# Expert results added in place in DRAM by accumulating scatters, with one copy to the output

## What was changed

The residual is stored to the first 2976 rows of one table, `acc_d`, and the row numbers of a token's two results now both point to the token's own row there. Each scatter adds to the table, and waits ahead of its issue until the scatter of the tile before it has landed. The three tables' loads, the additions on VectorE and the four stores are gone; one transfer from DRAM to DRAM, written as 496 pieces of 4,608 bytes, takes the table to the output. GpSimd waits once for the stores of the residual before the first scatter.

```diff
...
 W_COLS = 2 * FF + FF // 128 * D + D
 SPARE = NTILE - SLOTS // 128 + 1
 XS_ROWS = E * REGION + SPARE * 128
-Y_ROWS = SLOTS + (E + SPARE) * 128
-
-
-LP, CJ = 124, 6
-NP_ = B * S // (LP * CJ)
+ACC_ROWS = B * S + (E + SPARE) * 128
+
+
+OUT_P = 496
+assert B * S % OUT_P == 0 and OUT_P % 16 == 0
 ROUTE = 28
 ROUTE_SEL = 17
...
     txt_d = dram("txt_d", [B * S_TXT, D])
     img_d = dram("img_d", [B * N_PATCH, D])
     ord_d = dram("ord_d", [B, S_TXT])
-    r_d = dram("r_d", [B * S, D])
     xs_d = dram("xs_d", [XS_ROWS, ROW])
-    y_d = dram("y_d", [Y_ROWS, D])
+    acc_d = dram("acc_d", [ACC_ROWS, D])
     ctx = ExitStack()
     with ctx:
...
         hidT = sb("hidT", [128, 2, FF])
         y_raw = sb("y_raw", [128, 2, D])
         y_row = sb("y_row", [128, 2, D])
-        last_r, last_ya = sb("last_r", [LP, NP_, CJ, D]), sb("last_ya", [LP, NP_, CJ, D])
-        last_yb = sb("last_yb", [LP, 2, CJ, D])
         experts_w = sb("experts_w", [128, E, W_COLS])
         moe_scope.close()
...
             r_ready r_stored route gap_ready ex_ready k2_placed0 k2_placed1 k2_placed2 pos_ready rows_copied scattered counts_done tables
             tables_ready tails_stored0 tails_stored1 spare_stored zero_rows_ready attn_end moe_ones
             xt_loaded0 xt_loaded1 xt_loaded2 xt_loaded3 xT_done xT_ready up_done0 up_done1 w1_copied0 w1_copied1 w2_copied hid_ready0 hid_ready1
-            down_done y_biased y_ready y_stored0 y_stored1
-            r_loaded0 r_loaded1 r_loaded2 r_loaded3 ya_loaded0 ya_loaded1 ya_loaded2 ya_loaded3 yb_loaded0 yb_loaded1
-            last_chain last_out out_stored apart""".split()}
+            down_done y_biased y_ready y_stored0 y_stored1 out_stored apart""".split()}
         for e in range(E):
             s[f"expert_loaded{e}"] = sem(f"expert_loaded{e}")
         for k in range(4):
...
                 if b.has_b:
                     g = b.i - 1
                     sp.wait_ge(s["r_ready"], (g + 1) * G)
-                    sp.dma_start(r_d.rearrange("(b s) d -> s b d", s=S)[:, bass.ds(g * G, G), :], h_keep[0:S, :, :]).then_inc(s["r_stored"], 16)
+                    sp.dma_start(acc_d[0:B * S].rearrange("(b s) d -> s b d", s=S)[:, bass.ds(g * G, G), :], h_keep[0:S, :, :]).then_inc(s["r_stored"], 16)
             attn_bodies(sp, body)
...
                     sp.dma_start(to, of).then_inc(s[f"expert_loaded{e}"], 16)
             for e in range(2):
                 load_expert(e)
-
-            def pieces(a, k):
-                return a.rearrange("(p j) d -> p j d", p=LP)[:, k * CJ:(k + 1) * CJ, :]
             sp.wait_ge(s["scattered"], 16 * TOPK * B)
             for k in range(2):
...
                 if isinstance(i, int) and 3 + 4 * i + p < E:
                     load_expert(3 + 4 * i + p)
             expert_steps(sp, load_ahead)
-            for k in range(NP_):
-                sp.dma_start(last_r[:, k], pieces(r_d, k)).then_inc(s[f"r_loaded{k}"], 16)
-
             sp.wait_ge(s["y_stored0"], 16 * (NTILE // 2))
             sp.wait_ge(s["y_stored1"], 16 * (NTILE // 2))
-            for k in range(NP_):
-                sp.dma_start(last_ya[:, k], pieces(y_d[0:B * S, :], k)).then_inc(s[f"ya_loaded{k}"], 16)
-                at_least(sp, s["last_out"], k - 1)
-                sp.dma_start(last_yb[:, k % 2], pieces(y_d[B * S:SLOTS, :], k)).then_inc(s[f"yb_loaded{k % 2}"], 16)
-            for k in range(NP_):
-                sp.wait_ge(s["last_out"], k + 1)
-                sp.dma_start(pieces(out.rearrange("b s d -> (b s) d"), k), last_ya[:, k]).then_inc(s["out_stored"], 16)
-            sp.wait_ge(s["out_stored"], 16 * NP_)
+            sp.dma_start(out.rearrange("b s d -> (b s) d").rearrange("(p j) d -> p (j d)", p=OUT_P),
+                         acc_d[0:B * S].rearrange("(p j) d -> p (j d)", p=OUT_P)).then_inc(s["out_stored"], 16)
+            sp.wait_ge(s["out_stored"], 16)
...
                              ident[0:N_PATCH, 0:N_PATCH].unsqueeze(1).broadcast_to([N_PATCH, 128 // N_PATCH, N_PATCH])).then_inc(s["img_sel_ready"], 1)
             link(pool.memset(zero_rows[:], 0.0))
-            link(pool.iota(zero_rows[:, :, D:D + 1].bitcast(I32), pattern=[[128, max(E, SPARE)], [0, 1]], base=SLOTS + E * 128, channel_multiplier=1))
+            link(pool.iota(zero_rows[:, :, D:D + 1].bitcast(I32), pattern=[[128, max(E, SPARE)], [0, 1]], base=B * S + E * 128, channel_multiplier=1))
             pool.dma_start(xs_d[E * REGION:XS_ROWS, :].rearrange("(j p) w -> p j w", p=128), zero_rows[:, 0:SPARE, :]).then_inc(s["spare_stored"], 16)
             link(pool.memset(ones_first[:], 1.0))
             link(pool.affine_select(out=ones_first[:], in_=ones_first[:], compare_op=ALU.is_ge, fill=0.0, base=S - 1,
...
             pool.wait_ge(s["spare_stored"], 16)
-            pool.iota(zero_rows[:, :, D:D + 1].bitcast(I32), pattern=[[128, max(E, SPARE)], [0, 1]], base=SLOTS, channel_multiplier=1).then_inc(s["zero_rows_ready"], 1)
+            pool.iota(zero_rows[:, :, D:D + 1].bitcast(I32), pattern=[[128, max(E, SPARE)], [0, 1]], base=B * S, channel_multiplier=1).then_inc(s["zero_rows_ready"], 1)
...
                                     pattern=[[0, SL]], channel_multiplier=-1))
             link(pool.memset(neg_half[:], -0.5))
             link(pool.iota(from_end[:], pattern=[[-1, E]], base=E, channel_multiplier=0, allow_small_or_imprecise_dtypes=True))
-            link(pool.iota(dest0[:], pattern=[[B * S, TOPK], [S, G]], base=0, channel_multiplier=1, allow_small_or_imprecise_dtypes=True))
+            link(pool.iota(dest0[:], pattern=[[0, TOPK], [S, G]], base=0, channel_multiplier=1, allow_small_or_imprecise_dtypes=True))
             link(pool.iota(tt_["t"][:], pattern=[[1, NTILE]], base=0, channel_multiplier=0, allow_small_or_imprecise_dtypes=True))
             link(pool.memset(runsum[:], 0.0))
             link(pool.tensor_copy(nT[HALF:HALF + 1, 1, :].bitcast(F32R).rearrange("p (a b) -> p a b", b=128),
...
             def scatter_rows(i, p):
                 if (at := xtile_at(i, p, 1)) is not None:
                     tile, place = at
+                    at_least(pool, s[f"y_stored{p % 2}"], (i * 2 + p // 2) * 16)
                     wait_apart(pool, s["y_ready"], tile + 1)
-                    pool.indirect_dma_start(out=y_d, out_offset=bass.IndirectOffsetOnAxis(ap=xt[:, place, D:D + 1].bitcast(I32), axis=0),
-                                            in_=y_row[:, place % 2, :], in_offset=None).then_inc(s[f"y_stored{place % 2}"], 16)
+                    pool.indirect_dma_start(out=acc_d, out_offset=bass.IndirectOffsetOnAxis(ap=xt[:, place, D:D + 1].bitcast(I32), axis=0),
+                                            in_=y_row[:, place % 2, :], in_offset=None, compute_op=ALU.add).then_inc(s[f"y_stored{place % 2}"], 16)
+            pool.wait_ge(s["r_stored"], 16 * NG)
             expert_steps(pool, scatter_rows)
...
             expert_steps(dve, expert)
-            for k in range(NP_):
-                dve.wait_ge(s[f"r_loaded{k}"], 16)
-                dve.wait_ge(s[f"ya_loaded{k}"], 16)
-                dve.tensor_tensor(last_ya[:, k], last_ya[:, k], last_r[:, k], ALU.add).then_inc(s["last_chain"], 1)
-                dve.wait_ge(s["last_chain"], k + 1)
-                dve.wait_ge(s[f"yb_loaded{k % 2}"], 16 * (k // 2 + 1))
-                dve.tensor_tensor(last_ya[:, k], last_ya[:, k], last_yb[:, k % 2], ALU.add).then_inc(s["last_out"], 1)
-
-
         @block.tensor
```

## What the kernel has to compute

```python
h2 = layernorm(r) * ln2_g + ln2_b
p = softmax(h2 @ gate_w + gate_b)              # 8 experts, the best 2 are kept
out = r + sum(p_e * (gelu(h2 @ w1[e] + b1[e]) @ w2[e] + b2[e]) for e in best_2)
```

## Baseline

| what | value |
|---|---|
| time, median of 3 (lowest to highest) | 1374.71 us (1373.34 to 1376.85) |
| span of the profiled execution | 1358.6 us |
| time of that execution itself | not listed apart from the three above |
| busy PE / VectorE / ScalarE / GpSimd | 83% / 56% / 38% / 35% |
| granted TensorE clock, 1060 to 1270 us | 1.00 of full speed |
| TensorE busy, 1060 to 1200 us | 139.20 of 140.00 us |
| mean busy share of the 16 DMA engines, 1284 us to the end | 0.25, moving 103 GB/s |
| the same, 985 to 1013 us (expert weights are loaded) | 0.92, moving 231 GB/s |

### Its profile

How to read it: one execution, slowest core, us unless ns; L and a number is a source line. 1 busy time by engine, 2 the same in 40 slices (tenths; PEclk the granted TensorE clock), 3 DMA queues, 4 the chain that set the end, 5 groups by cost and what they waited for, 6 DMA issues and landing times.

```text
span 1358.6 us, 24107 instructions
## 1 busy us (share of the span) xinstructions
PE 1124.4 (83%) x7685; PEld 1010.1 (74%) x7685; DVE 757.8 (56%) x2073; ACT 518.1 (38%) x1099; POOL 475.8 (35%) x482
## 2 busy tenths in 40 slices
PE   1777999998998998999999998969258999999500
PEld 1656997986986986987987986848158999999500
DVE  4286546657667576565666646674424555555311
ACT  0433555444454454453454444423022333333100
POOL 5460224327337346346336327345311111111100
PEclk9877999998999898896996989976579999999855
DMA  8401000000000000000000000000285111111222
GB/s 179 93 23 49 3 9 1 1 18 18 1 18 19 1 18 18 0 18 18 0 18 18 0 10 18 1 9 18 55 205 144 39 41 41 41 40 39 91 104 101
DMA packets 63200, 52.19 MB, mean 38 GB/s; under 512 B 28879, under 2 KB 57028, under 8 KB 63125
## 3 DMA queue, kind: packets, MB, share of 16 engines
q1 hardware_dynamic: 42259, 35.90, 9.6%
q0 software_dynamic: 11024, 12.83, 3.6%
q10 hardware_dynamic: 9842, 2.57, 1.1%
HBM read 32.69 MB, written 18.48 MB: 38 GB/s over the span
## 4 chain that ended last, share of the span: by engine, by line
PE 40%; issue 17%; POOL 12%; DMA 8%; DVE 3%; ACT 1%; SPq 1%; POOLq 0%; DVEq 0%
PE bank L1557 10%; PE bank L1569 7%; PE bank L1505 5%; POOL score L736 5%; POOL xs_d L746 4%; DMA last_yb<-y_d 3%; PE bank L1525 3%; PE bank L1377 3%; PE bank L1492 3%; PE bank L1423 2%; DMA r_d<-h_keep 2%; PE bank L1414 2%; POOL k2bd L762 2%; DMA y_d<-y_row,xt 2%; PE bank L1528 1%
## 5 line engine op out<-in xcount | busy, mean ns | idle before, releaser
L736 POOL TENSOR_TENSOR score<-score,smax 96x384 f32<-96x384 f32 x192 | 158.2, 827 | 198.4 <-DVE smax L1176 196.7
L1505 PE MATMUL bank<-v,eT 96*96 96x65 f32 (+1 forms) x1536 | 169.4, 251 | 0.0
L1505 PEld LDWEIGHTS bank<-v,eT 96*96 96x96 f32 x1536 | 162.9, 181 | 0.9
L1557 PE MATMUL bank<-xT,w_now 96*128 96x128 f32 (+1 forms) x1296 | 156.0, 277 | 3.2 <-DVE w_now L478 1.8
L1557 PEld LDWEIGHTS bank<-xT,w_now 96*128 96x128 f32 (+1 forms) x1296 | 154.2, 193 | 3.9 <-DVE xT L1267 3.9
L923 ACT COPY eT<-bank 96x384 f32<-96x384 f32 x192 | 91.0, 474 | 169.0 <-PE bank L1492 166.8
L796 POOL DMA_INDIRECT y_d<-y_row,xt x54 | 51.7, 957 | 240.7 <-DVE y_row L1290 240.7
L1492 PEld LDWEIGHTS bank<-ident,score 96*96 96x96 f32 x768 | 82.5, 135 | 69.9 <-ACT score L927 47.4
L1492 PE MATMUL bank<-ident,score 96*96 96x96 f32 x768 | 105.6, 264 | 25.8 <-ACT score L927 25.5
L1569 PE MATMUL bank<-w_now,hidT 128*128 128x192 f32 x648 | 115.5, 329 | 0.0
L927 ACT ACTIVATE score<-score 96x384 f32<-96x384 f32 x192 | 100.2, 522 | 26.8 <-POOL score L736 26.5
(11 more groups left out here) (239 smaller groups left out, 2121.4 us busy)
## 6 DMA issues: line engine op xcount, KB each, us to landing
experts_w<-in_L_ffn_w SPq DMA_DIRECT2D x16, 576.0 KB
xt<-xs_d SPq DMA_DIRECT2D x54, 97.0 KB, 1.9
r_d<-h_keep SPq DMA_DIRECT2D x8, 279.0 KB
last_r<-r_d SPq DMA_DIRECT2D x4, 558.0 KB
last_ya<-y_d SPq DMA_DIRECT2D x4, 558.0 KB
last_yb<-y_d SPq DMA_DIRECT2D x4, 558.0 KB
out<-last_ya SPq DMA_DIRECT2D x4, 558.0 KB
txt_d<-txt_h SPq DMA_DIRECT2D x22, 84.0 KB, 1.7
```

The costliest lines, as they stand in the source:

```text
L736: pool.tensor_tensor(score[:, at], score[:, at], smax[:, at].unsqueeze(2).broadcast_to([SL, UH, SL]), ALU.subtract).then_inc(s["shifted"], 1)
L1505: ins = pe.matmul(z_bank[k % 2][0:SL, h * w:(h + 1) * w], eT[:, k % 2, h * SL:(h + 1) * SL], v[:, g, u * UH + h, :], start=True, stop=True)
L1557: ins = pe.matmul(banks[2 + h][:, j * 128:(j + 1) * 128], w1_now[0:HALF + c, p % 2, c, first:first + 128], xT[0:HALF + c, p % 2, c, :], st ...
```

## Expected

The end was taken as bound by transfers, the expert stage by TensorE with hardly any slack. 1374.7 us, less 64 saved at the end, plus 34 lost in the stage, gave 1345 us, range 1312 to 1394.

## Timing with the edit

Change in run time: -2.6%.

The changed kernel takes 1332.91 us (median of 4 runs, 1321.33 to 1337.65) against 1374.03 us for the kernel before (4 runs). The ratio is 0.9736, with a 95% interval of 0.9677 to 0.9795: 2.6% faster. The profiled execution took 1333.97 us with a span of 1332.1 us.

What follows compares the result with a forecast made beforehand.

Steps and rivals of the forecast that it cites:

- The end saves 64 us: From the last scatter to the end: 79 us of twelve chained transfers shrink to some 15 us, 64 us saved.
- The adding scatter lands 0.9 us later: Expert stage: reading the destination as well adds an estimated 0.9 us to the plain scatter's 2.3 us.
- Whatever it takes longer lengthens each step nearly one for one: Expert stage: scatter time beyond 2.3 us delays the next tile's load and transpose, less 0.1 to 0.2 us.
- the sum: Whole kernel: 1374.7 - 64 + 34 = 1345 us, the 34 being 45 tiles at 0.75 us in the expert stage.
- The stage gives 34 us back: Expert stage: some 45 tiles at 0.75 us each cost 34 us; the first eight wait for weights.
- The new wait of each scatter for the one before it costs little: Expert stage: issue 0.95 and landing 2.3 us fit a 4.85 us step with over a microsecond to spare.
- The way to the other side: Expert stage: adding takes 2.2 us more per scatter, steps grow 2 us, 90 us return, kernel 1400 us; slower 0.22.

## Looking back

### Why the prediction was nearly right, and where its steps were not

The forecast was 1345 us with 1312 to 1394 as range, and faster; measured were 1332.91 us, 41.1 less than before, where 30 less were forecast. The main cause of the outcome: the end of the kernel, from the last scatter on, fell from 80.3 to 13.1 us, and the expert stage gave 29.3 us of those 67.2 back, 25.2 of them because of the change. The attention part, which the change does not touch, ended 9.9 us later in the profile of the changed kernel.

- *The end saves 64 us, since twelve transfers in a chain on a quarter of the DMA engines become one on all of them.* Right, and measured at 67.2; the copy landed in 9.1 us where 12 had been put. Runs split the saving. With only the layout of the old end changed from 124 to 96 partitions, the DMA share there rose from 0.25 to 0.93 and the end took 27.9 us: 52.4 us come from the spread over the engines. With the changed kernel's copy made in four transfers of 124 separate pieces each, the share fell to 0.23 and the end grew from 13.1 to 28.8 us. The fusing of the additions into the scatters, which the change's words put first, is left with the last 14.8 us at the end. The Trainium skill, "DMA: Bandwidth & Descriptors", section "Why a DMA increments its semaphore by 16 and not by 1", says that a transfer uses the largest number of engines up to 16 that divides the slowest dimension of both sides, as the instruction carries it; by that rule 124 gives 4, and 96 and 496 give 16. The shares 0.25, 0.23 and 0.93 agree. A copy of 124 pieces that lie end to end ran at 0.67, as the 496 did at 0.68, so the number of pieces written in the program is not by itself what counts.
- *The adding scatter lands 0.9 us later.* Too small: 3.5 us against 2.3, so 1.2 us. The 0.9 was worked out from no row; it was a guess. Half of the 1.2 is GpSimd's own time for the instruction, 1551 ns against 954.
- *Whatever it takes longer lengthens each step nearly one for one.* This step failed. The cause was the right one: the load of a tile waits for the landing of the scatter that frees its buffer, and there was hardly any slack. But a scatter and the next scatter that depends on it lie two tiles apart. Five turns of the chain of waits took 10.82 us each for two tiles, against 2 x 4.85 = 9.70 before, so a step grew by 0.56 us and not by the 0.75 that the sum took. A growth of 1.2 us in the landing divides by two, less what was left of slack: 10.82 - 1.2 = 9.62 us would have fitted into 9.70.
- *The stage gives 34 us back, 45 steps of 0.75 us.* Measured were 29.3, but only 23.4 of them, 0.53 a step, lie in the 44 steps from the ninth scatter to the last but one. Another 1.8 us came in the last step, where a scatter waits for the one before it, and 4.1 in the first eight, for which the change is not the reason: the granted clock there was 0.86 against 0.96 before, and with the same stage at a clock of 0.97 they took 47.2 us, against 51.9 here and 47.8 before. The sum had nothing for either. A landing put too short, an effect put too large and these two together brought the total near 34: that it came so near is luck.
- *The new wait of each scatter for the one before it costs little, as issue (0.95 us) and landing (2.3) fit into a step.* Right, with more room than was counted: a landing is measured from the scatter's start, so the issue lies inside the 2.3 us. With the addition taken out and that wait kept, first to last scatter took 267.6 us against 265.1 before the change, and 267.5 in the kernel where only the cut of the end was changed and no scatter waits. In the changed kernel it held up four scatters of 54: two early ones, by 5.39 and 5.04 us while weights were loading, and the last two, by 2.34 and 2.21 us, whose results are ready before the scatter ahead has landed.
- *The way to the other side, 2.2 us more per scatter and 1400 us,* did not come: 1.2 us were added. Even 2.2 us would have cost about half of the 90 us that were put on it, as that chain of waits spreads it over two tiles; that is worked out and was not run.

That it is the buffer, and not the addition as such or the order of the scatters, was shown by one run: with the row numbers copied to a tile of their own, so that a load waits for VectorE and not for the scatter, scatters still landed in 3.5 us and still ran one after the other, but first to last scatter took 256.3 us and the kernel 1285.67 us, 0.9456 of the kernel before.

So the change as made gains by a copy that is spread over the engines and loses by its additions. From the ninth scatter on, where the clock no longer differs, to the end the kernel before took 297.6 us and the changed kernel 255.6. The old kernel with nothing but the cut on 96 partitions took 246.7, less than the changed one, since the adding scatters, one behind the other, cost 25.2 us in the stage and give 14.8 at the end. With the row numbers in a tile of their own the changed kernel took 227.6. Plain scatters with both the new cut and such a tile were not run, so whether the additions then pay at all stays open.

### What to carry to other kernels

When a few transfers in a row set the time, look at the mean busy share of the DMA engines there before rewriting what they do: 0.25, with VectorE busy for 10.87 of 74.6 us and the other engines idle, meant here a cut that kept a quarter of them busy, and another partition count alone gave 52.4 of 67.2 us. When a transfer becomes slower, follow what its landing frees until you are back at the same transfer, and count how many tiles that ring spans: here the added 1.2 us were divided by two. A buffer that a slow transfer holds only for a few index words is worth a copy of those words.

### What the runs showed of the hardware that was not expected

- An adding scatter of 128 rows of 768 bytes costs GpSimd 1551 ns in place of 954 and lands after 3.5 us in place of 2.3. Its queue carried 16,208 packets in place of 11,024, 96 more for each of the 54 scatters, with the same 12.83 MB counted. GpSimd's and the DMA queue's shares both grew, and neither lengthened a step of the stage, up to its last tiles, once the buffer was free.
- One transfer from DRAM to DRAM ran alike when written as 496 pieces of 4,608 bytes and as 124 of 18,432 that lie end to end (9.1 and 9.0 us), but at little more than a third of the speed as four transfers of 124 separate pieces of 4,608 bytes (25.2 us).
- The attention part, whose work no kernel here changes, ended between 966.90 and 985.63 us into the span. Differences below 18.7 us between single runs of these kernels say nothing, and the stretches of the trace were needed to read an effect of 29 us.
